# Two small-head attention layers of a decoder: rounds of four units in place of three

## The chip, the cores and the metric

One core of a Trainium2 chip runs the whole kernel. The metric is device time in microseconds (us) of one execution, from the first to the last of its work; lower is better. The profile names the engines PE (TensorE, matmuls), PEld (its weight loads), DVE (VectorE), ACT (ScalarE), POOL (GpSimd) and SP (SyncE).

## What is computed

The reference is a stack of twelve sublayers on x of 8 sequences x 128 tokens x 256 channels: four blocks, each with an attention or mixing layer, a cross-attention or second mixing layer, and a feed-forward layer, every one of the form `x = x + f(layernorm(x))`. The change touches two of them, the attention of block 1 (`l1a`) and the cross-attention of block 2 (`l2x`). Both have 32 query heads of width 8 on 8 key and value heads; cut to what matters:

```python
G, HG, HD = 8, 4, 8                      # groups, query heads per group, width
q = (Q @ w_q).reshape(B, S, G, HG, HD)
k = (K @ w_k).reshape(B, S, G, HD)
v = (V @ w_v).reshape(B, S, G, HD)
scores = einsum('bnghd,bmgd->bnghm', q, k) / sqrt(HD)
scores = where(causal, scores, -inf)     # l2x: a padding mask as well
attn = softmax(scores, axis=-1)
out = einsum('bnghm,bmgd->bnghd', attn, v).reshape(B, S, 256)
return out @ w_o                         # l2x: + b_o, K and V from the context
```

In `l1a` q and k are rotated by position first.

## The kernel before

All sublayers lie in one program. Each engine runs its own list of instructions, and all lists walk through the same plan of tiles, made once by `plans` (line 63). A tile of the plan is one use of one of the eight PSUM banks (128 x 512 f32). `banks` (line 165) gives the banks to the tiles in turn, in the order of the plan, so a tile gets the bank of the tile eight places ahead of it. On TensorE `begin` (line 697) waits until the earlier tile in the bank is freed, and `end` (line 704) tells the readers that the new tile is full. A tile is freed by the last instruction that reads it. Nearly every matmul is recorded at line 708, every transpose of the score tiles at line 768.

In the two small-head layers the work is cut into 64 units (`UNITS`), one for each of 8 sequences and 8 groups; a unit holds four heads' 128 x 128 scores and so fills one bank. `heads_plan` (line 146) sets the order of the tiles, in rounds of three units (`round_of`, line 160): 22 rounds, the last with one unit. Four kinds of tile stand in it:

- `s`, the scores of a unit. TensorE waits for the banks of all scores of the round, then writes the mask of each with one product of 128 x 512 bf16 (`causalb` or the padding mask with `identb`), then adds the score product of each, from the 32 rows of a row group, `r = 32 * (u % 4)`; three units use three row groups. DVE takes the maximum per head (line 1984), ACT the four exponentials of 128 x 128 (line 1451), the last of which frees the bank.
- `t`, four transposes of a unit's exponentials, one round after its scores. ACT copies the even units' (line 1457), DVE the odd units' (line 1993); the copy frees the bank.
- `pv`, the outputs and the row sums of four units, 32 products of 32 columns each, in four column groups, at the front of the second round after the last of the four units' scores. DVE divides (lines 2000 and 2004) and frees the bank.
- `o`, the projection of sixteen units' outputs, on DVE added to X (line 2016) with the statistics of the next norm.

In a round the order is: scores, `ws`, outputs, transposes of the round before, projection. `ws` stands in `l2x` alone, in round 14 (`SUMS_AT`): a product that adds up sums which ACT takes of the next layer's weights (line 1445, 128 x 2048 each, ahead of the exponentials of units 20, 26 and 32). From its result POOL rounds those weights (lines 642 to 646), which the next layer needs. Exponentials go to eight buffers in turn, unit by unit, and their transposed copies to eight others.

Of the kernel before, what the change touches and what calls it, by code (L numbers as in the profile page):

```python
# [38 lines left out]
EI = 96  # L39
KV, XH = 4, 16  # L40
UNITS = NB * 8
ROUNDS = -(-UNITS // 3)
EXP_COLS = 640
QUADS = NE // 4
QUAD_COLS = sum(W_QUAD.values())
QUAD_SLOTS = 4
CHUNKS = 3 * QUADS
L1F_NORM = 21
SUMS_AT = 14
ARENA_A = 5632  # L50
ARENA_B = 12288
V_WINDOWS = sum(W_L1A.values())
# [93 lines left out]
def heads_plan(sums_at=None):  # L146


    l = []
    for r in range(ROUNDS + 5):  # L150
        l += [("s", u) for u in round_of(r)]
        if r == sums_at:
            l += [("ws",)]
        l += [("pv", x) for x in range(UNITS // 4) if (4 * x + 3) // 3 + 2 == r]
        l += [("t", u) for u in round_of(r - 1)]
        l += [("o", bp) for bp in range(4) if (16 * bp + 15) // 3 + 4 == r]
    return l


def round_of(r):  # L160

    return range(3 * r, min(3 * r + 3, UNITS)) if r >= 0 else ()


def banks(plan):
# [17 lines left out]
def build(nc, a, out):  # L183
# [3 lines left out]
    with ExitStack() as ctx:  # L187
# [506 lines left out]
        def _(pe):  # L694
# [44 lines left out]
            def heads(layer, wo, pad):  # L739

                kbd = r3(wk(0, 8 * N), N)
                for key in heads_plan(SUMS_AT if layer == "l2x" else None):
                    if key[0] == "ws":
                        o = begin(layer, "ws")
                        pe.wait_ge(weight_sums, 3)
                        end(mm(o[:, 0:3], cst("ones"), sm(128, 3), True, True))
                        continue
                    if key[0] == "s":
                        if key[1] % 3:
                            continue  # L750
                        units = round_of(key[1] // 3)
                        os = [begin(layer, "s", u) for u in units]
                        for u, o in zip(units, os):
                            b = u // 8
                            if pad is None:
                                mm(o, identb[:, :], causalb[:, :], True, False)
                            else:
                                mm(r3(o, P), identb[:, :], pad[:, b * P:(b + 1) * P].unsqueeze(1).to_broadcast([P, 4, P]), True, False)
                        for u, o in zip(units, os):
                            r, b, c = 32 * (u % 4), u // 8, u // 4 % 2  # L760
                            end(mm(r3(o, P), XN[r:r + 32, c * N + b * P:c * N + (b + 1) * P],
                                   kbd[r:r + 32, 4 * c:4 * c + 4, b * P:(b + 1) * P], False, True), layer, "s", u)
                        continue
                    o = begin(layer, *key)
                    if key[0] == "t":
                        pe.wait_ge(*freed(J(layer, "s", key[1])))
                        for i in range(4):
                            ins = nc.tensor.transpose(o[:, i * P:(i + 1) * P],  # L768
                                                      wk(12288 + (key[1] % 8) * G + i * P, P), cst("ident"))
                        end(ins)  # L770
                    elif key[0] == "pv":

                        x = key[1]
                        pe.wait_ge(*freed(J(layer, "t", 4 * x + 2)))
                        pe.wait_ge(*freed(J(layer, "t", 4 * x + 3)))
                        for part in range(2):
                            for h in range(4):
                                for k in range(4):
                                    u = 4 * x + k
                                    window = v_windows[:, u * 32 + 24 - 8 * h:u * 32 + 56 - 8 * h] if part == 0 else ones_window[:, 24 - 8 * h:56 - 8 * h]  # L780
                                    ins = mm(o[32 * k:32 * k + 32, part * P:(part + 1) * P], window,
                                             wk(8192 + (u % 8) * G + h * P, P), h == 0, h == 3)
                        end(ins)
                    else:
                        bp = key[1]
                        for x in range(4):
                            pe.wait_ge(*freed(J(layer, "pv", 4 * bp + x)))
                        for i in range(2):
                            for c in range(2):
                                lo = (bp % 2) * G + (2 * i + c) * P  # L790
                                ins = mm(o[:, i * D:(i + 1) * D], XT[:, lo:lo + P],
                                         wo[:, c * D:(c + 1) * D], c == 0, c == 1)
                        end(ins)
# [13 lines left out]
            for g in range(2):  # L807
                o = begin("l0a", "h", g)
                need_xt("l0a", g)
                end(from_xt(o[0:64, :], 64, g, lambda c: w("g1T", c * 64, c * 64 + 64)))  # L810
            for rc in range(2):
# [3 lines left out]
                for g in range(2):  # L815
                    o = begin("l0a", "gate", rc, g)
                    pe.wait_ge(*freed(J("l0a", "h", g)))
                    end(mm(o, w("g2T", rc * P, rc * P + P, p1=64), wk(0 + g * G, G, 0, 64), True, True))
                    for n in ("u", "v"):
                        o = begin("l0a", n, rc, g)  # L820
                        end(from_xt(o, P, g, lambda c: w("WuT" if n == "u" else "WvT", c * D + rc * P, c * D + rc * P + P)))
            for bp in range(4):
                o = begin("l0a", "o", bp)
# [17 lines left out]
            for b in range(NB + 2):  # L841
                if b < NB:
                    for i, n in enumerate(("kc", "vc")):
                        o = begin("l0x", n, b)
# [3 lines left out]
                if b >= 2:  # L848
                    x = b - 2
                    o = begin("l0x", "kt", x)  # L850
# [4 lines left out]
            for bp in range(4):  # L855
                o = begin("l0x", "o", bp)
# [11 lines left out]
            o = begin("l0f", "r")  # L868
# [8 lines left out]
            for m in range(CHUNKS + 1):  # L877
                if m < CHUNKS:
# [3 lines left out]
                    for g in range(2):  # L882
                        for i, n in enumerate(("gate", "up")):
                            o = begin("l0f", n, m, g)
                            end(from_xt(o, P, g, lambda c: quad_cols(q)[:, ((2 * i + c) * 3 + part) * P:((2 * i + c) * 3 + part + 1) * P]))
                    if m == 0:
                        o = begin("l0f", "wt").bitcast(BF16)
# [4 lines left out]
                    for qq in range(QUADS):  # L892
                        if m == max(0, 3 * qq - 1):
                            for g in range(2):
                                o = begin("l0f", "wr", qq, g)
# [3 lines left out]
                if m >= 1:  # L899
                    x = m - 1  # L900
                    pe.wait_ge(dve_to_pe.sem, dve_to_pe.next())
                    for bp in range(4):
                        o = begin("l0f", "acc", bp) if x == 0 else bank(J("l0f", "acc", bp))
# [14 lines left out]
            for c in range(2):  # L918
                for g in range(2):
                    for n in ("q", "qs", "k", "ks"):  # L920
                        o = begin("l1a", n, c, g)
# [11 lines left out]
            for t in range(-4, 35):  # L933
                w, r = t // 4 + 1, t % 4
                if 0 <= t < 32:
# [3 lines left out]
                    for s_ in range(2):  # L939
                        o = begin("l1x", "s", t, s_)  # L940
# [6 lines left out]
                if w < 8:  # L947
# [3 lines left out]
                    if r == 0:  # L951
                        o = begin("l1x", "k", w)
                        end(from_xt(o, P, g, lambda c: wx("k", c * G + kv * P, c * G + kv * P + P)))
                    if r == 1:
                        o = begin("l1x", "k2", w)
                        pe.wait_ge(*freed(J("l1x", "k", w)))
                        end(mm(o, cst("ones"), l1x_sq(0), True, True))
                    for hh in ((0, 1), (2, 3), (), ())[r]:
                        o = begin("l1x", "q", w, hh)
                        h = 4 * kv + hh  # L960
                        end(from_xt(o, P, g, lambda c: wx("q", c * 2048 + h * P, c * 2048 + h * P + P)))
                    if r == 2:

                        o = begin("l1x", "rq", w)
# [5 lines left out]
                    if r == 3:  # L970
                        o = begin("l1x", "rt", w)
# [4 lines left out]
                    if kv == 0:  # L976
                        b = 4 * g + r
                        o = begin("l1x", "v", g, r)
# [3 lines left out]
                if 1 <= t < 33:  # L982
                    x = t - 1
                    pe.wait_ge(dve_to_pe.sem, dve_to_pe.next())
                    for kc in range(2):
                        o = begin("l1x", "t", x, kc)
# [4 lines left out]
                if 2 <= t < 34:  # L991
                    x = t - 2
                    g, kv, b = x // 16, x // 4 % 4, x % 4
                    o = begin("l1x", "pv", x)
# [7 lines left out]
                if 3 <= t:  # L1002
                    x = t - 3
                    o = begin("l1x", "o", x)
# [11 lines left out]
            o = begin("l1f", "r")  # L1016
# [6 lines left out]
            for n in range(32):  # L1023
                e, bp = n // 2 % 8, n // 16 * 2 + n % 2
                o = begin("l1f", "e", e, bp)
# [16 lines left out]
            for g in range(2):  # L1042
# [4 lines left out]
                if g == 1:  # L1047
                    o = begin("l2a", "dt")
# [4 lines left out]
                for cc in range(6):  # L1053
                    if (g, cc) == (0, 3):
                        ln("l2a", (1,))
                    o = begin("l2a", "c", cc, g)
# [3 lines left out]
            for b in range(NB):  # L1060
                o = begin("l2a", "x", b)
# [5 lines left out]
            for b in range(NB + 4):  # L1067
                if b < NB:
                    pe.wait_ge(decay_steps.sem, decay_steps.next())
                    for hh in range(2):  # L1070
                        o = begin("l2a", "seg", b, hh)
                        end(mm(o, cst("strict"), XN[:, (b % 2) * 1024 + hh * G:(b % 2) * 1024 + (hh + 1) * G], True, True))
                    o = begin("l2a", "cb", b)
                    end(mm(o[:, 0:P], wk(4 * N + b * P, P), wk(5 * N + b * P, P), True, True))
                if 3 <= b < NB + 3:
                    x = b - 3
# [1496 lines left out]
```

## Time and profile before

| | us |
|---|---|
| runs of the kernel before | 1624.1, 1626.41, 1626.81 |
| their median | 1626.41 |
| the profiled execution | 1624.33 |
| its span in the profile | 1622.5 |
| TensorE busy | 1451.9 (89%) |
| DVE busy | 998.6 (62%) |
| ACT busy | 731.3 (45%) |
| POOL busy | 427.1 (26%) |
| mean granted clock of TensorE | 0.948 of 2.4 GHz |

The span is that of all instructions of the profiled execution; 1.8 us lie around it. The stages of the twelve sublayers follow each other, so a time in one of them adds to the whole unless it hides in the same stage. All times of the rows are from the start of the span.

### The profile page before, as it was taken

To read this page: it belongs to the slowest core of one execution; us is meant where nothing else is said; L and a number is where in the kernel's file an instruction comes from. 1 tells how busy PE (TensorE), PEld (TensorE's weight loads), DVE (VectorE), ACT (ScalarE), POOL (GpSimd) and SP (SyncE) were. 2 spreads that over 40 slices of the span, in tenths; PEclk is the share of its full clock that TensorE was granted. 3 is DMA by queue.
4 is the path that set the end of the run, shared out by engine and by line. 5 is a ranking of instruction groups with operands and counts; after the bars stand their busy time and mean duration, and the time that the engine had idled before them with its cause. 6 is when DMAs were issued, how large, how long until landed. Compare 5 with 4: busy or idle time off the path is not lost.

```text
span 1622.5 us, 25682 instructions
## 1 busy us (share of the span) xinstructions
PE 1451.9 (89%) x9792; PEld 916.7 (56%) x9792; DVE 998.6 (62%) x1788; ACT 731.3 (45%) x1739; POOL 427.1 (26%) x372
## 2 busy tenths in 40 slices
PE   7869999998999789999989988989966989999788
PEld 3545555554566455556557855755643445555636
DVE  6774322225687577777775886837779675665531
ACT  2542111112777456555553556468746452352220
POOL 1230000000000377777770000200561324144000
PEclk9969999999999899999999999999988899999789
DMA  7110311003000300000001000010010100000000
GB/s 242 40 65 1 93 29 30 1 0 156 1 3 2 118 7 7 7 8 7 7 1 72 1 22 0 19 60 2 2 67 1 53 1 3 1 2 2 27 0 26
DMA packets 21805, 48.11 MB, mean 30 GB/s; under 512 B 1458, under 2 KB 16947, under 8 KB 20532
## 3 DMA queue, kind: packets, MB, share of 16 engines
q1 hardware_dynamic: 21684, 46.47, 8.2%
q8 instruction: 79, 1.29, 0.3%
q14 instruction: 42, 0.34, 0.1%
HBM read 41.22 MB, written 5.24 MB: 29 GB/s over the span
## 4 chain that ended last, share of the span: by engine, by line
PE 61%; DVE 23%; ACT 7%; issue 4%; POOL 4%; DMA 0%; DVEq 0%; ACTq 0%; POOLq 0%
PE PS L708 46%; PE PS L906 5%; DVE work L2175 5%; PE PS L768 3%; PE PS L1192 2%; PE PS L944 2%; ACT work L1451 2%; PE PS L720 2%; DVE work L2111 2%; DVE small L1736 2%; DVE WA L2078 1%; POOL XN L687 1%; DVE small L2089 1%; DVE small L2091 1%; PE PS L988 1%
## 5 line engine op out<-in xcount | busy, mean ns | idle before, releaser
L708 PE MATMUL PS<-XT,WB 128*128 128x512 f32 x656 | 301.9, 610 | 4.0 <-DVE XT L1762 4.0
L708 PEld LDWEIGHTS PS<-XT,WB 128*128 128x128 f32 x656 | 126.4, 195 | 147.1 <-issue 145.4
L1451 ACT ACTIVATE work<-PS,small 128x128 f32<-128x128 f32 x512 | 138.0, 416 | 47.3 <-DVE small L1984 47.3
L1956 DVE TENSOR_TENSOR work<-PS,work 128x512 f32<-128x512 f32 x48 | 33.1, 691 | 168.1 <-PE PS L708 168.0
L543 POOL TENSOR_SCALAR small<-small 128x4 f32<-128x4 f32 x22 | 5.1, 231 | 432.1 <-DVE small L1739 432.0
L1407 ACT ACTIVATE work<-PS 128x512 f32<-128x512 f32 x48 | 28.7, 597 | 194.6 <-PE PS L708 194.6
L708 PE MATMUL PS<-XT,WA 128*128 128x512 f32 (+1 forms) x248 | 113.8, 612 | 2.1 <-DVEq L2178 2.1
L1984 DVE TENSOR_REDUCE small<-PS 128x4 f32<-128x512 f32 x128 | 80.6, 685 | 45.1 <-PE PS L708 44.8
L687 POOL TENSOR_TENSOR XN<-work,WB 128x512 f32<-128x512 f32 x64 | 67.5, 1073 | 125.1 <-PE PS L708 125.1
L708 PE MATMUL PS<-WA,XT 128*128 128x256 f32 (+2 forms) x416 | 88.4, 375 | 4.7 <-DVE XT L2004 3.0
L2175 DVE SCALAR_TENSOR_TENSOR work<-PS,vec,work 128x508 f32<-128x508 f32 (+2 forms) x108 | 80.2, 743 | 13.2 <-DVE work L2175 6.6
L906 PE MATMUL PS<-WB,work 128*128 128x256 f32 x384 | 86.6, 379 | 0.0
L708 PEld LDWEIGHTS PS<-WA,XT 128*128 128x128 f32 x416 | 76.8, 208 | 14.9 <-issue 6.3
L708 PEld LDWEIGHTS PS<-XT,WA 128*128 128x128 f32 (+1 forms) x248 | 47.1, 194 | 65.0 <-issue 58.7
L906 PEld LDWEIGHTS PS<-WB,work 128*128 128x128 f32 x384 | 72.9, 190 | 17.5 <-issue 7.7
L708 PE MATMUL PS<-work 128*128 128x64 f32 (+4 forms) x368 | 75.3, 351 | 5.0 <-DVE work L2226 3.8
L708 PE MATMUL PS<-XN,WB 128*128 128x512 f32 x128 | 66.1, 626 | 9.3 <-POOL XN L687 8.6
L720 PE MATMUL PS<-cst,XN 128*128 128x128 f32 x176 | 38.0, 373 | 39.7 <-DVE XN L1749 39.2
L708 PEld LDWEIGHTS PS<-work,WA 128*32 128x32 f32 (+1 forms) x2056 | 55.3, 110 | 29.2 <-issue 26.2
L2089 DVE TENSOR_REDUCE small<-PS 128x2 f32<-128x512 f32 x64 | 43.4, 678 | 44.3 <-PE PS L944 22.8
L708 PE MATMUL PS<-work,WA 128*32 128x128 f32 (+1 forms) x2056 | 67.0, 275 | 3.4 <-DVE work L1993 1.8
L1481 ACT ACTIVATE XN<-PS,small 128x256 f32<-128x256 f32 x64 | 35.6, 559 | 73.8 <-DVE small L2091 71.8
(359 smaller groups left out, 2982.8 us busy)
## 6 DMA issues: line engine op xcount, KB each, us to landing
WB<-in_l0f SPq DMA_DIRECT2D x8, 768.0 KB, 7.6
WB<-in_l1x SPq DMA_DIRECT2D x1, 6144.0 KB, 17.3
WB<-in_l0f SPq DMA_DIRECT2D x32, 96.0 KB, 6.7
WB<-in_l2f SPq DMA_DIRECT2D x1, 3072.0 KB, 10.3
WA<-in_l3a SPq DMA_DIRECT2D x1, 2624.0 KB, 8.9
WB<-in_l3f SPq DMA_DIRECT2D x1, 2064.0 KB, 7.7
WA<-in_l1f SPq DMA_DIRECT2D x1, 2056.0 KB, 10.8
C<-in_ctx SPq DMA_DIRECT2D x2, 1024.0 KB, 7.3
```

The costliest lines, as they stand in the source:

```text
L687: nc.gpsimd.tensor_tensor(r3(l3a_step(n), 64), wk(14336 + n * 8, 8).unsqueeze(2).to_broadcast([P, 8, 64]), tri_halves.unsqueeze(1).to_broa ...
L708: mm = lambda o, l, r, s, e: nc.tensor.matmul(o, l, r, start=s, stop=e)
L720: ins = nc.tensor.transpose(o[:, i * P:(i + 1) * P], source[:, b * D + c * P:b * D + (c + 1) * P], cst("ident"))
L768: ins = nc.tensor.transpose(o[:, i * P:(i + 1) * P], wk(12288 + (key[1] % 8) * G + i * P, P), cst("ident"))
L906: ins = nc.tensor.matmul(o[:, i * D:(i + 1) * D], l0f_h(x)[:, b * P:(b + 1) * P], quad(x // 3, "down")[:, x % 3 * D:(x % 3 + 1) * D], star ...
L944: ins = nc.tensor.matmul(o[:, i * D:(i + 1) * D], l1x_q(t // 4, 2 * s_ + i)[:, r * P:(r + 1) * P], wk(8192 + (t // 4 % 2) * 1024 + r * D, ...
L1451: f(wk(12288 + (u % 8) * G + h * P, P), bank(j)[:, h * P:(h + 1) * P], ACT.Exp, bias=sm(704 + (u % 8) * 4 + h, 1)).then_inc(*act_step(*([j ...
L1481: f(l1x_p(t)[:, q * D:(q + 1) * D], bank(j)[:, i * D:(i + 1) * D], ACT.Exp, bias=sm(704 + (t % 4) * 16 + 4 + q, 1), scale=sm(640 + (t // 4 ...
L1956: v.tensor_tensor(l0f_h(m)[:, lo:lo + G], bank(j), l0f_s(m)[:, lo:lo + G], ALU.mult).then_inc(*dve_step(j))
L1984: v.tensor_reduce(sm(704 + (u % 8) * 4, 4), r3(bank(j), P), AX.X, ALU.max, negate=True).then_inc(*dve_step(dve_to_act))
L2089: v.tensor_reduce(sm(base + 2 * s_, 2), r3(bank(j), D), AX.X, ALU.max).then_inc(*dve_step())
L2175: v.scalar_tensor_tensor(d[:, :, k:P], p[:, :, 0:P - k], vec(taps[0], taps[1] + 3 - k), d[:, :, k:P], ALU.mult, ALU.add).then_inc(*dve_ste ...
```

## The change

Rounds have four units in place of three, so there are 16 full rounds in place of 22, in both layers. The score products of a round come from all four row groups. The outputs of four units now stand in the second round after these units' scores, one in each round from 2 to 17, and transposes still follow one round behind. Projections stand in rounds 7, 11, 15 and 19. `ws` moves from round 14 to round 10, that is from behind the scores of unit 44 to behind those of unit 43. The same products, exponentials, copies and projections are made; the banks are still given out in the order of the plan.

```diff
-ROUNDS = -(-UNITS // 3)
+ROUNDS = UNITS // 4
...
-SUMS_AT = 14
+SUMS_AT = 10
...
-        l += [("pv", x) for x in range(UNITS // 4) if (4 * x + 3) // 3 + 2 == r]
+        l += [("pv", x) for x in range(UNITS // 4) if x + 2 == r]
         l += [("t", u) for u in round_of(r - 1)]
-        l += [("o", bp) for bp in range(4) if (16 * bp + 15) // 3 + 4 == r]
+        l += [("o", bp) for bp in range(4) if 4 * bp + 7 == r]
...
 def round_of(r):
 
-    return range(3 * r, min(3 * r + 3, UNITS)) if r >= 0 else ()
+    return range(4 * r, 4 * r + 4) if 0 <= r < ROUNDS else ()
...
                     if key[0] == "s":
-                        if key[1] % 3:
+                        if key[1] % 4:
                             continue
-                        units = round_of(key[1] // 3)
+                        units = round_of(key[1] // 4)
                         os = [begin(layer, "s", u) for u in units]
```

## Rows read from the trace of the kernel before

**Rows 1.** Windows of the two stages: stretch, its length, busy us (instructions) of each engine, granted clock, DMA.

```profile
417.00:533.00 116.00, 108.64 (x1504) 72.58 (x1504) 86.89 (x146) 85.97 (x290) 1.27 (x2) 0.99 0.01 2
1076.00:1202.00 126.00, 110.19 (x1514) 72.99 (x1511) 90.82 (x158) 89.59 (x294) 46.96 (x17) 0.98 0.03 10
```

**Rows 2.** Timeline of TensorE in l1a: start, length, engine, line, operation, out<-in, count [idle before].

```profile
434.18 0.81 PE L708 MATMUL PS<-causalb,identb 128*128 128x512 bf16 x3
434.92 1.13 PE L708 MATMUL PS<-work,XN 32*128 32x512 f32 x6
435.99 1.96 PE L708 MATMUL PS<-work,WA 128*32 128x128 f32 x64
437.87 1.53 PE L768 MATMUL PS<-cst,work 128*128 128x128 f32 x12
439.24 0.81 PE L708 MATMUL PS<-causalb,identb 128*128 128x512 bf16 x3
...
444.30 0.81 PE L708 MATMUL PS<-causalb,identb 128*128 128x512 bf16 x3
...
448.21 0.81 PE L708 MATMUL PS<-causalb,identb 128*128 128x512 bf16 x3 [0.58 <-ACT work L1451]
...
463.38 1.89 PE L708 MATMUL PS<-WA,XT 128*128 128x256 f32 x8
465.11 0.81 PE L708 MATMUL PS<-causalb,identb 128*128 128x512 bf16 x3
```

**Rows 3.** The same view for DVE.

```profile
436.08 1.89 DVE L1984 TENSOR_REDUCE small<-PS 128x4 f32<-128x512 f32 x3 [1.12 <-PE PS L708]
```

**Rows 4.** The same view for ACT.

```profile
436.81 3.21 ACT L1451 ACTIVATE work<-PS,small 128x128 f32<-128x128 f32 x12 [0.87 <-DVE small L1984]
...
441.86 3.21 ACT L1451 ACTIVATE work<-PS,small 128x128 f32<-128x128 f32 x12 [1.36 <-DVE small L1984]
444.88 1.17 ACT L1457 ACTIVATE work<-PS 128x512 f32<-128x512 f32 x2
446.92 3.21 ACT L1451 ACTIVATE work<-PS,small 128x128 f32<-128x128 f32 x12 [0.87 <-DVE small L1984]
```

**Rows 5.** Timeline of TensorE at the starts of both stages.

```profile
417.71 0.81 PE L708 MATMUL PS<-causalb,identb 128*128 128x512 bf16 x3 [1.48 <-ACTq L1466]
...
1077.72 1.23 PE L708 MATMUL PS<-WA,identb 128*128 128x512 bf16 x3 [1.27 <-DVE WA L2253]
...
1080.90 1.04 PE L708 MATMUL PS<-WA,identb 128*128 128x512 bf16 x3
```

**Rows 6.** Timeline of ACT: first exponentials of both stages, and a weight sum.

```profile
420.66 6.31 ACT L1451 ACTIVATE work<-PS,small 128x128 f32<-128x128 f32 x24 [1.71 <-DVE small L1984]
...
1081.72 6.31 ACT L1451 ACTIVATE work<-PS,small 128x128 f32<-128x128 f32 x24 [6.09 <-DVE small L1984]
...
1109.99 1.96 ACT L1445 ACTIVATE WB<-WB 128x2048 f32<-128x2048 f32 x1
```

**Rows 7.** Timeline at both stages' ends, TensorE and DVE.

```profile
521.57 1.95 PE L708 MATMUL PS<-work,WA 128*32 128x128 f32 x64
...
526.34 1.95 PE L708 MATMUL PS<-work,WA 128*32 128x128 f32 x64 [0.92 <-DVE work L1993]
...
533.65 0.16 DVE L1745 SCALAR_TENSOR_TENSOR small<-small 128x4 f32<-128x4 f32 x1
...
1200.10 0.16 DVE L1745 SCALAR_TENSOR_TENSOR small<-small 128x4 f32<-128x4 f32 x1
```

**Rows 8.** Windows, columns as in rows 1: half clock at l1a's start, waits in l2x.

```profile
419.20:422.80 3.60, 3.60 (x12) 0.80 (x9) 1.89 (x3) 2.14 (x9) 0.00 (x0) 0.53 0.00 0
1112.90:1124.10 11.20, 8.59 (x114) 5.42 (x110) 7.88 (x14) 10.44 (x33) 0.00 (x0) 1.00 0.01 1
```

**Rows 9.** Timeline of POOL in l2x: the first and the last of nine.

```profile
1153.77 1.98 POOL L642 TENSOR_SCALAR WB<-WB,small 128x2048 f32<-128x2048 f32 x1 [99.47 <-DVE small L2011]
...
1192.42 5.38 POOL L646 TENSOR_SCALAR WB<-WB 128x2048 bf16<-128x2048 f32 x1
```

## The prediction, made before the changed kernel was run

> **What bounds the kernel now.** I read the page first. One core, a span of 1622.5 us, and two places where the score reduction (L1984) and the exponentials (L1451) run; only these two stages hold code that the change touches. The view by windows then prices them [rows 1]: the first small-head layer (l1a) runs from 417 to 533 with TensorE busy 108.6 of 116 us, the second (l2x) from 1076 to 1202 with 110.2 of 126 us. DVE and ACT stand at 70 to 75% in both. So TensorE leads, and the question is what ends its waits. The timeline of TensorE inside l1a [rows 2] shows the round as a repeating unit. A round with outputs takes 434.18 to 439.24 = 5.06 us without a gap: mask products 0.74, score products 1.07, outputs 1.89, transposes 1.36. A round without outputs takes 444.30 to 448.21 = 3.91 us, and its last 0.58 us is a wait for ACT. Four units cost (3 x 5.06 + 3.91) / 3 = 6.36 us, plus 1.73 us per projection, 463.38 to 465.11 [rows 2].
>
> That wait of 0.58 us is the reading which decides. Its releaser is "ACT work L1451", an exponential. Where does TensorE wait for an exponential ahead of mask products, which read none? In `begin` (L697): a score tile needs its PSUM bank back. The `banks` planner (L165) hands the eight banks out in the order of the plan, so a tile reuses the bank of the tile eight places ahead of it in the plan, and a score bank comes free only with the last exponential of its unit.
>
> **The change, part by part.**
>
> (a) *Score products in fours.* The products of a round use one row group each. Three of them, six instructions, take 1.07 us from first start to the next operation [rows 2], and the outputs already keep four column groups going, 64 instructions in 1.89 us. The unknown is the fourth row group. Bounds: nothing, as the second and the third seem to cost; or its own 1.07 us if it ran by itself. I take 0, since the outputs' row shows four groups sharing the array; both ends go on to the rivals. Sixteen rounds of scores instead of 22 then save TensorE 6 x 1.07 = 6.4 us a layer. This is real work removed, if TensorE were the bound.
>
> (b) *Masks, transposes, outputs, projections.* Their numbers stay: 64 mask products, 64 x 4 transposes, 16 outputs, 4 projections. Per round of four: masks 0.74 x 4/3 = 0.99, scores 1.07, outputs 1.89, transposes 1.36 x 4/3 = 1.82; in all 5.77 us. A projection adds 1.73.
>
> (c) *The banks.* This is the part with a price. A full round had at most three scores, one output, three transposes: 7 tiles, at times 8, with a projection. It now has 4 + 1 + 4 = 9 tiles against 8 banks. Counting eight places back from the scores of round r+1, they reuse the banks of scores 2, 3 and 4 of round r and of its output. So `begin` of the next four scores, all four of which stand ahead of the first mask product (L752), waits for the exponentials of the *fourth* unit of the round that has just been scored. Before, it was the exponentials of the first or second unit, most of which were over by then. In a round with a projection (10 tiles) it is scores 3 and 4 and the output, so the same wait. The other new pairs are harmless: transpose 4 of round r reuses the bank of score 1 of that round, whose exponentials are over at 4.0 us, and it is wanted at 5.3.
>
> The chain per round is then: masks and scores 0.99 + 1.07 = 2.06; to the first reduction 436.08 - (434.18 + 1.81) = 0.10 [rows 3]; reduction to first exponential 0.73, as 436.08 leads to 436.81 on ACT [rows 3, 4]; three more units at 3.02 / 3 = 1.00 each, from 441.86 to 444.88 [rows 4]; the fourth unit up to TensorE's next start 1.29, which is 446.92 to 448.21, the same wait as before for one unit [rows 2, 4]. Sum **P = 2.06 + 0.10 + 0.73 + 3.01 + 1.29 = 7.19 us**. The same sum for one unit gives 1.81 + 0.10 + 0.73 + 1.29 = 3.93, against the 3.91 measured for the round without outputs, so the terms are sound. Against TensorE's 5.77 us of work, it idles 1.42 us per round; with a projection TensorE has 7.50 us of work and is itself the bound. What is queued behind the waiting scores is the next outputs and transposes; all that this round had is done by then.
>
> ACT needs 4.01 + 1.17 (two copies [rows 4]) = 5.18 us per round, DVE 4 x 0.61 + 1.3 + 2 x 0.65 = 5.0: neither is the bound; their latency in series is.
>
> (d) *l1a as a whole.* Round 0 starts at 417.71 [rows 5]. Its first exponential was at 420.66 [rows 6]; one more mask, part of it at half clock, makes it 420.95. Rounds 0 and 1 wait for no bank of each other, so ACT runs eight units at 1.02 (24 exponentials in 6.31 [rows 6]) and round 2 starts at 420.95 + 8.1 + 0.28 = 429.35. Rounds 2 to 14: 13 x 7.19 + 2 x 0.31 (projections in rounds 7 and 11) = 94.1, so round 15 starts at 523.45. Its exponentials end after 2.89 + 4.01, the two copies 1.17 later, and outputs 14 begin at +8.21. From there the tail is as before: outputs 14 to outputs 15 is 521.57 to 526.34 = 4.77, from there to the norm of the next layer 533.65 - 526.34 = 7.31 [rows 7]. End 523.45 + 20.29 = 543.75 against 533.65: **+10.1 us**.
>
> (e) *l2x.* Round 0 starts at 1077.72 at half clock [rows 5], its first exponential was at 1081.72 [rows 6], now 1082.2; round 2 at 1090.6. The three weight sums (L1445, 1.96 us each [rows 6]) fall ahead of rounds 5 and 8 and in the middle of round 6. The copies of the round before end 2.89 + 4.01 + 1.17 = 8.07 us after its start, 0.88 us into the next round; a sum ahead of a round's exponentials ends 1.96 later, at 2.84, and the first exponential is due at 2.89: hidden, just. With more than 0.05 us of delay it would begin to cost. The one inside round 6 lies between exponentials: +1.96. End 1090.6 + 94.1 + 1.96 + 20.29 = 1206.95 against 1200.10 [rows 7]: **+6.9 us**. l2x loses less, because all three sums now stall TensorE there (around the first two TensorE has 2.6 us of idle in 11.2 [rows 8]).
>
> (f) *POOL.* The weights' rounding (L642 to L646) starts when `ws` is done, at 1153.77, and ends at 1197.80 [rows 9], 2.3 us ahead of the layer's end. With `ws` in round 10, at about 1156, it ends at 1200, 7 us ahead of the new end. No cost; if the layer came out shorter than by my sum, this cover would shrink.
>
> (g) *Clock.* Between the transposes of round 1 and round 2 TensorE now stands idle some 3.7 us. At l1a's start, after a gap of 1.48 us [rows 5], it fell to 1.2 GHz: granted 0.53 from 419.2 to 422.8 [rows 8]; l2x starts the same way. Shorter waits inside l2x had no fall behind them (1.00 from 1112.9 to 1124.1, with 2.6 us of idle in it [rows 8]). With 3.7 us a fall at round 2 is likely. Its price: three masks and scores took 1077.72 to 1080.90 = 3.18 us there against 1.81 [rows 2, 5], so 1.4 us a layer, bounds 0 and 2.1. I add 2 us for both.
>
> The Trainium skill, TensorEngine Tiling (Array Packing), "PSUM Bottleneck" and "PSUM Pressure", says that packing row tiles speeds TensorE up but not the emptying of PSUM, and takes more banks at a time; by it the 12.8 us of (a) stay off the path and the sum is nothing or worse. Its table of speedups, up to four times for 32 rows, would by itself give all 12.8. The rows of (c) decide for the former.
>
> **Sum:** 10.1 + 6.9 + 2 = +19 us on the profiled execution's 1624.33 us (span 1622.5), so 1643.3; that execution lies 2.1 us under the median of three, 1626.41. I forecast 1626.4 + 19 = **1645 us**.
>
> **The rivals.**
>
> *Faster: the exponentials don't hold the banks up.* If scores came free in time, the round would be limited by outputs that wait for ACT's copies: copies end at 8.07 + 0.14, outputs and transposes take 3.71 more, which over two rounds is (8.2 + 3.71) / 2 = 5.96 us a round. Each layer would lose 13 x (7.19 - 5.96) - 2 x 1.42 = 13.2 us of my sum: 1645 - 26 = 1619 us. It decides once four units' exponentials take under 2.7 us in place of 4.3. The count of banks speaks against it.
>
> *Slower by far: half clock all through.* TensorE is busy 80% of a round, in bursts. If the clock fell, each round had 5.77 x 2 = 11.5 us of work: about +4.3 x 28 = 120 us, or +55 if only masks and scores were hit: 1700 and up. Against it: from 1112.9 to 1124.1 it was busy 8.59 of 11.2 us, 77%, with the clock at 1.00 [rows 8]. The Trainium skill, TensorE: Matmul & The Clock Gate, "A second HAM failure mode: psum-queue depth-cycling", describes just this, short idles between groups that cycle through banks; this trace doesn't bear it out at that share.
>
> *The fourth row group runs by itself:* +1.07 on the chain of 28 rounds, +30 us, 1675.
>
> *Nothing changes:* the new wait is where I put it, but saved scores and removed stalls make up for it; 1626. I see no term of that size.
>
> **How the numbers follow.** Forecast 0.82, faster 0.06, half clock 0.05, fourth group alone 0.04, no change 0.03. The forecast's own spread: P is uncertain by 0.1 x 26 rounds = 2.6 us, the clock by 0 to 4.2 against my 2, the start of each stage by 1, the two medians by 1.3; doubled for what lies outside, 1637 to 1653. That leaves out 0.18. Chances: slower 0.91, same 0.03, faster 0.06. (Under 0.2%, some 3.3 us, a measurement of this kernel can't be told from no change.)
>
> **What the changed profile would show.** Right: rounds 7.2 us apart on TensorE, an idle of about 1.4 us ahead of each four mask products with ACT L1451 as releaser; 7.5 us where a projection stands; four scores in 1.07 us; exponentials of four units back to back, then two copies, then about 2 us of idle on ACT. Stages of some 127 and 131 us. Wrong: scores of 2.1 us; no idle ahead of the masks (the bank count is wrong); idle ahead of the outputs instead (the first rival); a low clock inside the stages.

## The result, and the profile after

The changed kernel takes 1646.2 us (median of 5 runs, 1638.4 to 1649.5) against 1624.3 us (median of 5, 1622.5 to 1626.8) for the kernel before: a ratio of 1.0128, 95% interval 1.0102 to 1.0155, so 22 us slower. The forecast was 1645, 19 us above the median then known.

The profiled execution is the fastest of the five: 1638.4 us, span 1636.6 us. Both kernels by windows, the two changed layers and what lies between and behind them (columns as in rows 1). Before:

```profile
417.70:533.70 116.00, 108.64 (x1504) 72.56 (x1504) 87.52 (x149) 85.45 (x289) 1.27 (x2) 0.99 0.01 4
1077.70:1200.10 122.40, 109.75 (x1506) 72.71 (x1506) 87.70 (x151) 89.59 (x294) 45.23 (x14) 0.99 0.02 5
...
1200.10:1622.50 422.40, 352.62 (x3454) 218.17 (x3454) 242.89 (x497) 152.79 (x269) 94.10 (x100) 0.90 0.05 17
533.70:1077.70 544.00, 500.62 (x2104) 332.02 (x2105) 386.13 (x660) 297.53 (x648) 243.04 (x207) 0.97 0.07 25
```

After:

```profile
417.70:547.40 129.70, 100.42 (x1490) 70.76 (x1504) 85.77 (x149) 84.93 (x289) 1.28 (x3) 0.99 0.01 3
1088.20:1220.60 132.40, 105.36 (x1506) 71.59 (x1506) 85.99 (x151) 89.30 (x294) 46.26 (x16) 0.97 0.02 4
1220.60:1636.60 416.00, 346.31 (x3452) 213.35 (x3454) 242.76 (x497) 152.72 (x269) 92.79 (x98) 0.91 0.05 17
547.40:1088.20 540.80, 496.03 (x2104) 327.75 (x2104) 385.35 (x660) 297.26 (x648) 242.80 (x207) 0.97 0.07 25
```

l1a is 13.7 us longer (129.7 against 116.0), l2x 10.0 us (132.4 against 122.4): 23.7 us, about what the medians show. TensorE does less work in both, DVE and ACT about the same: what was added is waiting. (In l1a 14 of TensorE's 1504 records are missing after, all of masks, 0.22 us apart: some 3 of the 8.2 us that its busy time seems to have lost. l2x, with 4.4 us less, has them all.) The other two stretches hold no changed line and are 9.6 us *shorter* in this one execution (540.8 against 544.0, 416.0 against 422.4), with 6 us less TensorE time in the last for nearly the same instructions. TensorE's granted clock fits that: over the whole span it is 0.954 here, 0.948 in the kernel before and 0.947 to 0.951 in the four slower executions of the changed one. The two profiled executions alone would have given 14 us. A stretch that the change doesn't touch is the control; the medians and the two layers are the measure.

The timeline of TensorE in l2x after, the rows that answer to [rows 2]:

```profile
1109.79 1.02 PE L708 MATMUL PS<-WA,identb 128*128 128x512 bf16 x4 [1.07 <-ACT work L1451]
1110.74 1.14 PE L708 MATMUL PS<-work,XN 32*128 32x512 f32 x8
1111.81 1.95 PE L708 MATMUL PS<-work,WA 128*32 128x128 f32 x64
1113.70 1.97 PE L768 MATMUL PS<-cst,work 128*128 128x128 f32 x16
1117.12 1.02 PE L708 MATMUL PS<-WA,identb 128*128 128x512 bf16 x4 [1.46 <-ACT work L1451]
...
1141.01 1.02 PE L708 MATMUL PS<-WA,identb 128*128 128x512 bf16 x4 [3.35 <-ACT work L1451]
...
1146.72 1.89 PE L708 MATMUL PS<-WA,XT 128*128 128x256 f32 x8
1148.72 1.02 PE L708 MATMUL PS<-WA,identb 128*128 128x512 bf16 x4
```

A round is 1109.79 to 1117.12 = 7.33 us, of which 1.46 us is the wait ahead of the masks, released by an exponential. Eight score instructions in four row groups take 1.07 us (1110.74 to 1111.81), to the hundredth what six in three took. A round with a projection takes 7.71 us, without a gap that matters. In l1a the same wait reads otherwise: one mask product of each round is missing from the records ("x3" where four were issued), and the view names DVE L1993 as the releaser. Where a count is short, the name beside it isn't to be trusted; the spacing is.

ACT in the same stretch, which answers to [rows 4]:

```profile
1112.63 4.24 ACT L1451 ACTIVATE work<-PS,small 128x128 f32<-128x128 f32 x16 [2.12 <-DVE small L1984]
1116.64 1.20 ACT L1457 ACTIVATE work<-PS 128x512 f32<-128x512 f32 x2
```

Sixteen exponentials back to back, two copies, 2.12 us of idle until the next reduction. The release comes 1117.12 - 1112.63 = 4.49 us after the first exponential.

### The profile page after: what moved, and what is told of

Same layout as the page of the kernel before. It is cut to its first block, busy times and chain, and to the rows that moved or that the text cites. A ratio compares the mean times of both kernels' runs of the same rounds, so it can differ in the third digit from the quotient of the medians.

```text
span 1636.6 us, 25688 instructions
## 1 busy us (share of the span) xinstructions
PE 1428.4 (87%) x9776; PEld 904.7 (55%) x9792; DVE 994.2 (61%) x1788; ACT 730.2 (45%) x1739; POOL 426.5 (26%) x372
## 3 DMA queue, kind: packets, MB, share of 16 engines
q8 instruction: 79, 1.29, 0.3%
## 4 chain that ended last, share of the span: by engine, by line
PE 56%; DVE 25%; ACT 8%; issue 6%; POOL 4%; DMA 0%; DVEq 0%; ACTq 0%; POOLq 0%
PE PS L708 43%; PE PS L906 5%; DVE work L2175 5%; ACT work L1451 3%; PE PS L944 2%; PE PS L1192 2%; DVE small L1984 2%; DVE work L2111 2%; DVE small L1736 1%; PE PS L720 1%; DVE WA L2078 1%; POOL XN L687 1%; DVE small L2089 1%; PE PS L988 1%; DVE small L2091 1%
## 5 line engine op out<-in xcount | busy, mean ns | idle before, releaser
L1451 ACT ACTIVATE work<-PS,small 128x128 f32<-128x128 f32 x512 | 135.8, 425 | 67.8 <-DVE small L1984 67.8
```

The lines of the kernel that those rows point to most:

```text
L1451: f(wk(12288 + (u % 8) * G + h * P, P), bank(j)[:, h * P:(h + 1) * P], ACT.Exp, bias=sm(704 + (u % 8) * 4 + h, 1)).then_inc(*act_step(*([j ...
```

## The experiments

An edit that adds or takes lines shifts the numbers of those behind it: the exponentials, L1451 in both kernels, stand at L1452, L1450 or L1457 in some of the rows below, and DVE's division, L2004, at L2003 or L2010.

**Own bank waits.** Theory: the waits of all four banks stand ahead of the first mask, and the one that ends last is for the fourth unit's exponentials.

```diff
-                        os = [begin(layer, "s", u) for u in units]
-                        for u, o in zip(units, os):
-                            b = u // 8
+                        os = []
+                        for u in units:
+                            os.append(begin(layer, "s", u))
+                            b, o = u // 8, os[-1]
```

> The changed kernel, but each mask product waits only for its own bank, in place of all four banks ahead of the first mask. Bank theory (a round is the series scores, reduction, sixteen exponentials, release, next scores): masks 1 and 2 move into the idle time, as their banks come free with the exponentials of units 2 and 3; only two masks of 0.24 us stay behind the release, so a round shrinks from 7.34 to about 6.8 us, by 0.5 x 26 rounds = 13 us in all, each layer by 6 to 7 us. Rival (the idle time ahead of the masks is really for DVE's copies, the releaser that the profile of l1a prints): no round changes, 7.3 us. Rival that TensorE in bursts of four is itself the cost: no change either.

Measured: 1630.9 us (median of 10), ratio to the kernel before 1.0034 (1.0016 to 1.0051), so 15 us faster than the changed kernel, where 13 was expected. The timeline of TensorE in l2x:

```profile
1109.35 0.77 PE L708 MATMUL PS<-WA,identb 128*128 128x512 bf16 x2
1110.76 0.60 PE L708 MATMUL PS<-WA,identb 128*128 128x512 bf16 x2 [0.64 <-ACT work L1452]
1111.30 1.14 PE L708 MATMUL PS<-work,XN 32*128 32x512 f32 x8
...
1116.06 0.77 PE L708 MATMUL PS<-WA,identb 128*128 128x512 bf16 x2
1117.47 0.60 PE L708 MATMUL PS<-WA,identb 128*128 128x512 bf16 x2 [0.64 <-ACT work L1452]
```

Two masks go early, two wait: rounds of 6.71 us, 0.62 us shorter. Two masks out of the chain are 0.43 of them; the other 0.19 us is a quicker start, 0.06 us from the end of the releasing exponential to the mask (1117.42 to 1117.47) where the changed kernel took 0.25 (1116.87 to 1117.12). The masks depend on nothing but their bank, so a wait that moves with them is a wait for banks, and neither DVE's copies nor bursts on TensorE.

**Cheap exponentials, in rounds of four and of three.** These two tell whether the saved TensorE work of (a) is real, and whether the exponentials hide it. One exponential takes all four heads of a unit, with the maximum of the first head alone, so this is not the softmax of the reference.

```diff
-                        for h in range(4):
-                            f(wk(12288 + (u % 8) * G + h * P, P), bank(j)[:, h * P:(h + 1) * P], ACT.Exp,
-                              bias=sm(704 + (u % 8) * 4 + h, 1)).then_inc(*act_step(*([j] if h == 3 else [])))
+                        f(wk(12288 + (u % 8) * G, G), bank(j), ACT.Exp,
+                          bias=sm(704 + (u % 8) * 4, 1)).then_inc(*act_step(j))
```

> The changed kernel with one exponential of 128 x 512 per unit in place of four of 128 x 128; all four heads then use the maximum of the first, so this part of the computation is changed. ACT needs about 0.5 us per unit in place of 1.0. Bank theory: the chain falls to 2.02 + 0.09 + 0.73 + 2.0 + 0.5 = 5.3 us, below TensorE's 5.7 us of work, so rounds take 5.75 us with no idle ahead of the masks, and l1a's heads take some 108 us. Rival (bursts on TensorE, or DVE): rounds stay above 6.5 us.

> The kernel before with the same single exponential per unit (the maximum of the first head for all four). Rounds with outputs stay at 5.06 us, rounds without fall from 3.91 to 3.5; four units 6.2 us, l1a's heads some 113 us. So with this cheap exponential rounds of four should be the faster ones, by 5 us a layer and about 10 to 12 us in all, the sign turned; if rounds of four lose here too, the bank theory is wrong.

Measured, one execution each: 1597.0 us in rounds of four, 1607.5 in rounds of three. From the first reduction to the next layer's norm (L1745 in the kernel before), l1a takes 105.5 against 109.9 us, l2x 107.3 against 111.0; with the four exponentials it was 127.4 and 128.5 against 113.7 and 119.1. The order is turned round, by 8 us in the layers. TensorE and DVE in l1a, rounds of four:

```profile
449.42 0.81 PE L708 MATMUL PS<-causalb,identb 128*128 128x512 bf16 x3 [0.27 <-issue]
450.16 1.14 PE L708 MATMUL PS<-work,XN 32*128 32x512 f32 x8
...
453.11 1.97 PE L768 MATMUL PS<-cst,work 128*128 128x128 f32 x16
455.35 0.81 PE L708 MATMUL PS<-causalb,identb 128*128 128x512 bf16 x3 [0.27 <-issue]
```

```profile
453.72 0.95 DVE L1999 RECIPROCAL work<-PS 128x128 f32<-128x128 f32 x1
454.70 0.29 DVE L2003 TENSOR_TENSOR XT<-PS,work 128x128 f32<-128x128 f32 x1
```

Rounds take 5.93 us, not 5.75. TensorE's work ends at 453.11 + 1.80 = 454.91; the fourth score bank was the output's, which DVE's division frees at 454.99, the last of the four to come. So the next wait of the same kind stood right behind the one removed, 0.2 us long.

**Five banks for scores, three for the rest.**

```diff
+            own = layer in ("l1a", "l2x") and key[0] in ("s", "t", "pv", "ws", "o")
+            if own:
+                k = key[0] == "s"
+                bank_of.append(apart[k] % 5 if k else 5 + apart[k] % 3)
+                apart[k] += 1
```

> The changed kernel with five banks in turn for scores and the other three for outputs, transposes and projections. Theory (nine tiles don't go into eight banks, wherever they are put): scores then wait only for the third unit's exponentials, 1 us earlier, but the fourth transpose of a round waits for the bank of the first, which ACT copies only after the round's sixteen exponentials, at 7.5 us; rounds 8.2 us, with the idle time ahead of the last transposes, over 20 us slower than the changed kernel in all. Rival (only the score banks matter): rounds of 6.3 us, 25 us faster.

Measured, one execution: 1706.4 us, 60 slower than the changed kernel, three times what I expected. TensorE in l1a:

```profile
462.80 0.81 PE L714 MATMUL PS<-causalb,identb 128*128 128x512 bf16 x3
463.54 1.14 PE L714 MATMUL PS<-work,XN 32*128 32x512 f32 x8
464.61 1.96 PE L714 MATMUL PS<-work,WA 128*32 128x128 f32 x64
466.49 1.09 PE L774 MATMUL PS<-cst,work 128*128 128x128 f32 x8
468.43 0.66 PE L774 MATMUL PS<-cst,work 128*128 128x128 f32 x4 [0.84 <-DVE XT L2010]
470.19 1.11 PE L774 MATMUL PS<-cst,work 128*128 128x128 f32 x4 [1.11 <-ACT work L1463]
```

and the window over the layer:

```profile
434.00:574.00 140.00, 109.64 (x1445) 70.36 (x1456) 78.74 (x132) 74.07 (x254) 1.26 (x2) 0.90 0.01 2
```

The waits are where I put them: none ahead of the masks, one ahead of the third transposes for the output's bank, one ahead of the fourth for ACT's late copy. What I had left out is the granted clock: 0.90 over the layer, where it was 1.00 in the changed kernel's rounds; TensorE's own work, spread over waits that come to about 2 us a round, ran at 1.2 GHz part of the time, and the last transposes of the round shown take 1.11 in place of 0.65 us. So the half-clock rival, which got a chance of 0.05, is real one step further along. In l2x some rounds of the same run ran at full clock throughout:

```profile
1200.49 1.03 PE L714 MATMUL PS<-WA,identb 128*128 128x512 bf16 x4
...
1208.60 1.03 PE L714 MATMUL PS<-WA,identb 128*128 128x512 bf16 x4
```

```profile
1200.49:1224.81 24.32, 18.84 (x280) 12.44 (x279) 16.29 (x30) 15.72 (x56) 3.05 (x2) 1.00 0.01 2
```

They take 8.1 us, as expected, 0.77 more than in the changed kernel, and one with a projection (1224.81 to 1234.64) 9.8 in place of 7.7 us. By these, an estimate, 13 rounds in each layer make some 25 us of waits. From the first reduction to the next norm the two layers are 63 us longer (159.8 and 159.0 against 127.4 and 128.5), so most of the rest goes with the clock. The same two waits stand in rounds at full clock and in rounds with half clock in them; what makes it fall isn't shown.

**Own bank waits in rounds of three.** The same edit on the kernel before.

> The kernel before (rounds of three) with each mask product waiting only for its own bank. Bank theory: only the rounds that wait (0.58 us ahead of the masks, four or five a layer, and the ones around the weight sums in l2x) gain, some 0.4 us each, so 4 to 6 us in all, 0.3%: a small version of the gain of 13 us that the same edit has with rounds of four. Rival (own waits help because of the order of mask products as such): a gain in every round, also those of 5.06 us, and over 10 us in all.

Measured: 1618.7 us (median of 12), ratio 0.9965 (0.9950 to 0.9980), 5 to 6 us faster; the layers 111.6 and 117.0 us against 113.7 and 119.1. Inside l1a the round without outputs has lost its wait, the full ones are as long as before (5.06 us):

```profile
439.13 0.59 PE L708 MATMUL PS<-causalb,identb 128*128 128x512 bf16 x2
...
444.19 0.59 PE L708 MATMUL PS<-causalb,identb 128*128 128x512 bf16 x2
...
447.14 1.04 PE L708 MATMUL PS<-causalb,identb 128*128 128x512 bf16 x3
...
452.64 0.59 PE L708 MATMUL PS<-causalb,identb 128*128 128x512 bf16 x2
```

(Of its 0.58 us about 0.2 are left ahead of the next round's third mask, which is why that row of three masks lasts 1.04 us. The rows with x2 have lost their first mask's record, 0.22 us earlier.) From 443.97 to 452.42 the round without outputs and the one behind it take 8.45 us, where 3.91 + 5.06 = 8.97 stood before. The wait of 0.58 us in the rounds of three was thus the same bank wait in the small, as the prediction read it.

**The second weight sum at a round's start.**

```diff
-                    if layer == "l2x" and key[0] == "s" and key[1] in (20, 26, 32):
-                        i = (key[1] - 20) // 6
+                    if layer == "l2x" and key[0] == "s" and key[1] in (20, 28, 32):
+                        i = (20, 28, 32).index(key[1])
```

> The changed kernel with the second weight sum moved from ahead of unit 26, in the middle of round 6, to ahead of unit 28, the first of round 7. Theory: ahead of a round's exponentials ACT idles 2.1 us, which hides the sum; in the middle it adds its 1.9 us to the round. So round 6 falls from 9.2 to 7.3 us and l2x by 1.9 us, with l1a unchanged. Rival (ACT's total work is what counts): l2x unchanged.

Measured, one execution: 1641.4 us; l1a 127.0 us, as in the changed kernel. TensorE and ACT:

```profile
1138.83 1.02 PE L708 MATMUL PS<-WA,identb 128*128 128x512 bf16 x4 [1.46 <-ACT work L1451]
...
1146.17 1.02 PE L708 MATMUL PS<-WA,identb 128*128 128x512 bf16 x4 [1.46 <-ACT work L1451]
```

```profile
1146.64 2.05 ACT L1445 ACTIVATE WB<-WB 128x2048 f32<-128x2048 f32 x1
1148.44 0.34 ACT L1445 ACTIVATION_READ_ACCUMULATOR WB<-WB 128x1 f32 x1
1149.01 4.25 ACT L1451 ACTIVATE work<-PS,small 128x128 f32<-128x128 f32 x16 [0.23 <-DVE small L1984]
```

Round 6 falls from 9.22 (1131.79 to 1141.01) to 7.34 us, and from the start of round 5 to the end of the layer it is 94.2 us in place of 96.1. Over the layer from the first reduction only 1.3 of these 1.9 us are left, since rounds 0 to 2 fell on other stretches of half clock. Ahead of a round the sum is hidden with 0.23 us to spare; I had reckoned 0.05.

**ws two rounds later.**

```diff
-SUMS_AT = 10
+SUMS_AT = 12
```

> The changed kernel with the sum product ws in round 12 in place of 10, so 15 us later. Theory: POOL's rounding of the weights (44 us) ended at 1212.4, 8 us ahead of the layer's end at 1220.5; it now ends at 1227, the first half's root and scale 3.5 us later, so that the next layer's DVE steps, wanted at 1223.4, wait till 1231: 7 to 8 us slower behind l2x, none inside it. Rival (this work is hidden anyway): no change.

Measured, one execution: 1655.1 us, 9 above the changed kernel, where 7 to 8 was expected. POOL, then DVE:

```profile
1227.19 5.37 POOL L646 TENSOR_SCALAR WB<-WB 128x2048 bf16<-128x2048 f32 x1
1232.64 0.23 POOL L658 TENSOR_SCALAR small<-small 128x4 f32<-128x4 f32 x1
1232.95 1.04 POOL L659 TENSOR_TENSOR small<-small 128x4 f32<-128x4 f32 x1
```

```profile
1225.35 0.25 DVE L1739 BATCH_NORM_AGGREGATE small<-small 128x2 f32<-128x6 f32 x2
1234.09 0.18 DVE L1745 SCALAR_TENSOR_TENSOR small<-small 128x4 f32<-128x4 f32 x1 [8.50 <-POOL small L659]
```

A wait of 8.5 us, at the end of l2x. It comes one step sooner than expected: the roots of the norm itself stand behind the rounding in POOL's order.

**A softmax with one maximum for the four heads.** The run with cheap exponentials pointed to a kernel that is whole: any shift that all scores of a head share leaves its softmax as it is, in exact arithmetic. A head whose scores all lie far under the largest of its unit could lose them to underflow; no such input was tried.

```diff
-                        v.tensor_reduce(sm(704 + (u % 8) * 4, 4), r3(bank(j), P), AX.X, ALU.max, negate=True).then_inc(*dve_step(dve_to_act))
+                        v.tensor_reduce(sm(704 + (u % 8) * 4, 1), bank(j), AX.X, ALU.max, negate=True).then_inc(*dve_step(dve_to_act))
```

with the single exponential from above, in rounds of four and of three.

> Rounds of four with a whole softmax that takes the maximum over a unit's 512 scores of a row, all four heads, in place of one for each head, and so needs one exponential of 128 x 512 per unit. Nothing is left out: any shift that all scores of a head share gives the same softmax. DVE's reduction writes one column in place of four; expected 0.6 us as before. So the same rounds as with the first head's maximum, 5.93 us, and 1597 us: 28 us faster than the kernel before.

> Rounds of three with the shared maximum: as with the first head's maximum, 1607 us. Bank theory: with cheap exponentials rounds of four are the faster ones by 8 us over both layers (and the rest is the clock elsewhere). Rival (rounds of four are never better): 1607 against 1607.

> Rounds of four, shared maximum, each mask product waiting for its own bank alone, and the second weight sum moved from ahead of unit 26 to ahead of unit 28, the start of a round. In the run with one exponential the four banks' wait ended with DVE's division (the output's bank, 0.27 us of idle and 5.93 us a round); with own waits three masks go ahead of it, so rounds are TensorE's own 5.73 us: 0.2 x 26 = 5 us less, some 1592 us.

Measured: rounds of four 1597.1 us, ratio 0.9843 (0.9817 to 0.9868); rounds of three 1606.6 us, 0.9903 (0.9878 to 0.9928). So rounds of four, which lost 1.3%, win 0.6% once a unit's exponentials take 0.6 us in place of 1.0. With own bank waits and the moved sum the rounds are 5.71 us and the layers 102.4 and 103.0 us in place of 105.5 and 107.2, but the whole is 1596.8 us, ratio 0.9835 (0.9809 to 0.9861), where 1592 was expected: the 7 us in the layers weren't seen. TensorE in l1a, now without a wait that matters:

```profile
444.96 0.81 PE L708 MATMUL PS<-causalb,identb 128*128 128x512 bf16 x3
...
450.68 0.81 PE L708 MATMUL PS<-causalb,identb 128*128 128x512 bf16 x3
```

In its profiled execution l1a begins 2.4 us later and what follows l2x takes 421.0 us against 413.2, though neither stretch was changed. A last pair, with the sums ahead of units 12, 20 and 28 and `ws` in round 9, asked whether this is a loss or scatter.

> Rounds of four, shared maximum, own bank waits, weight sums ahead of units 12, 20 and 28 and ws in round 9. The layers as in the run with the sum at 28 (102.4 and 103.0 us from first reduction to the next norm); POOL's rounding ends a round earlier, so its 0.3 us ahead of the next norm goes. Some 1592 to 1596 us, 28 to 32 us faster than the kernel before.

> The same without the own bank waits. Rounds of 5.93 us in place of 5.71, so each layer 3 us longer and the whole 6 us longer than the kernel beside it: some 1599 us. If the two come out equal again in time while their layers differ by 3 us each, what is saved in the layers is lost elsewhere (TensorE's clock).

Measured: 1594.6 us, ratio 0.9823 (0.9799 to 0.9847), with own waits; 1597.9 us, 0.9842 (0.9819 to 0.9865), without. The layers are 102.4 and 102.7 against 105.5 and 105.8 us, 6.2 us less; the medians differ by 3.3 us, and the intervals overlap. In the layers the gain is as expected; whether part of it is given back elsewhere stays open. The first of these is the fastest kernel of the study, 30 us under the kernel before.

## Why the prediction was right, and where it was off

*The number: nearer than its parts.* The kernel before came out at 1624.3 us, 2.1 under the median that I started from, and the change cost 21.9 us for my 19. The two misses offset each other, and that 1645 lies 1 us from 1646.2 is luck; that it is slower, by about this much and by this wait, is not.

*What bounds, and the bank count of (c): right.* The wait stands where it was put, ahead of the masks, in every round from 2 to 15 but those behind a projection, and its releaser is an exponential. Own bank waits move it, cheap exponentials remove it, another split of the banks moves it to the transposes.

*The size of a round: P was 7.19, measured 7.33 to 7.34 us.* This is the term that was too small. Masks and scores took 0.95 + 1.07 = 2.02 us (2.06 expected), the reduction and the first exponential came as reckoned; but from the first exponential to the next mask it was 4.49 us, not 4.30. I took the one-unit release, 1.29 us, and added three units at the pitch of their starts. The sixteenth exponential starts when that says, 3.77 us after the first. Two things grow behind it, by 0.1 us each: it takes 0.477 us where the fourth of a row took 0.378, and the first mask follows its end by 0.25 us (1116.87 to 1117.12) where the kernel before took 0.14 (448.07 to 448.21). Over 13 rounds in two layers 0.15 us makes 3.9 of the 4.7 us that the layers' sum fell short.

*(a) Scores of four row groups cost what three cost: right,* 1.07 us, so the end of my bounds at nothing holds and the rival of the fourth group falls. With cheap exponentials rounds of four win 4.4 and 3.7 us in the two layers: of the 6.4 us a layer, that is what no wait hides.

*(b), (d) l1a: +10.1 and a share of (g) expected, +13.7 measured.* Round 2 starts at 429.2 as reckoned (429.35). The tail, from outputs 14 to the norm, is as before. A round with a projection took 7.71 us where I had 7.50.

*(e) l2x: +6.9 and a share of (g) expected, +10.0 measured.* The sums ahead of rounds 5 and 8 are hidden, the one inside round 6 costs 1.9 us, as the moved sum shows.

*(f) POOL: right.* Its rounding ended at 1212.4, 8 us ahead of the layer's end; two rounds' delay, 15 us, ate that, and the norm waited 8.5 us.

*(g) Clock at round 2: right in kind.* From 429 to 433 the granted share is 0.57, and the masks and scores of round 2 take 3.5 us in place of 2.0, 1.5 us of price against my 1.4; in l2x the round is 1.2 us longer than the next.

```profile
429.00:433.00 4.00, 3.81 (x20) 1.16 (x24) 0.18 (x1) 1.02 (x3) 0.00 (x0) 0.57 0.00 0
438.00:535.00 97.00, 78.77 (x1207) 56.87 (x1220) 67.70 (x115) 68.48 (x236) 1.26 (x2) 1.00 0.01 2
```

The second row is the rest of l1a: TensorE busy 81% at full clock, so the half-clock rival didn't come true in the changed kernel. By the Trainium skill's page TensorE: Matmul & The Clock Gate, "A second HAM failure mode: psum-queue depth-cycling", short idles between groups of matmuls make the clock swing between its levels. The changed kernel's rounds, at 1.00 with 1.46 us of idle in each 7.33, speak against it; the run with five score banks, at 0.90, bears it out in part of its rounds.

*The faster rival* fell with the bank count, though its point of decision was near: it named exponentials of under 2.7 us for four units, and with 2.5 us the rounds took 5.93 us, where it had 5.96, though for another wait than the one it named (the output's bank, not ACT's copies): the near agreement of the two numbers is luck.

## What to carry to other kernels

When work is regrouped, count the buffers in turn before counting the work: if a round asks for more tiles than there are banks, the first operation of the next round waits for the last reader of this one, and the whole chain in between becomes the round's length. Place each wait at the operation that needs the buffer, not at the head of the group; that alone gave 15 us in the bursty order and 5 in the old one. A regrouping that loses may win once the engine in the chain is made cheaper, so the two belong in one experiment.

## What the runs showed of the hardware that I had not expected

- Four row groups of 32 rows, 512 columns f32 each, take the same 1.07 us as three.
- Of exponentials issued 0.25 us apart, the later ones take longer: 0.367 us for the first of a row, 0.378 for the fourth, 0.477 for the sixteenth.
- TensorE with four bank waits ahead of a product starts it 0.25 us after the end of the exponential that releases it; with three, in the kernel before, 0.14; with only its own, 0.06. That it is the number of waits which makes the difference is the likely reading, not a tested one.
- A maximum over 128 x 512 costs DVE 0.6 us whether it leaves one column or four.
- TensorE's clock fell in many rounds with two waits (0.90 granted over l1a with five score banks) but not in all of them (1.00 from 1200.49 to 1224.81), and in none of the changed kernel's rounds from 3 on, with one wait of 1.5 us in 7.3. The stretch behind l2x, whose code is the same in all kernels here, took 413 to 424 us in the profiled executions of this study; differences of several us between kernels can lie there.
